# Scanning two states at once across two PSUM banks in a selective-scan kernel

### What does this kernel compute?

```python
u = jax.nn.silu(conv(u))
dt, Bm, Cm = jnp.split(x_dbl, [DT_RANK, DT_RANK + D_STATE], axis=-1)
dt = jax.nn.softplus(jnp.einsum('blr,dr->bld', dt, dt_proj_w) + dt_proj_b)
A = -jnp.exp(A_log)
def step(h, inputs):
    dt_t, B_t, C_t, u_t = inputs
    dA = jnp.exp(dt_t[:, :, None] * A)
    h = dA * h + (dt_t * u_t)[:, :, None] * B_t[:, None, :]
    y = jnp.einsum('bdn,bn->bd', h, C_t)
    return (h, y)
y = ys + u * D
y = y * jax.nn.silu(z)
return jnp.einsum('bld,ed->ble', y, out_proj_w)
```

### What was edited?

A scan now runs over two slots in one instruction: 770 elements, which are twice one carry column and 384 positions. The decays of a pair lie end to end over the seam of two PSUM banks, with a zero column ahead of each, so that the scan starts afresh from the carry held in the driving term's own first column. The driving terms are written into the state tile h, and the scan writes over them. h has two copies, and a third part that holds the C products and the token's state. ScalarE copies the last column of a tile into the first column of the next (carry), in two pieces. The decay ring becomes two pairs in four banks, in place of three single banks; B on PSUM has one bank in place of two. VectorE and GpSimd make two B products each per tile, of four slots, and the silu block stands behind decay 5 in place of decay 6.

```diff
-DA_RING = 3
-SILU_AT = 6
+J = N // 2
+RESET = 127
+SILU_AT = 5
...
-        dbu = sb("dbu", [P, 10, T])
-        dbp = sb("dbp", [P, 6, T])
-        h = sb("h", [P, N, T + 1])
-        hc = sb("hc", [P, 2 * Q, T])
+        h = sb("h", [P, 3, N, T + 1])
+        hc = h[:, 2, 0:2 * Q, 0:T]
+        of_token = h[:, 2, :, T]
...
-        def da(r, c):
-            return bank((r * N + c) % DA_RING)
-
-        def b_ps(r, k):
-            return bank(3 + (r + k) % 2)
-
-        y_ps, ua_ps, zb_ps = bank(5), bank(6), bank(7)
+        flat = ps[:].rearrange("p b t -> p (b t)")
+
+        def da(c):
+
+            at = 1024 * (c // 2 % 2) + (RESET + 1 if c % 2 == 0 else 512 + 1)
+            return flat[:, at:at + T]
+
+        def da_pair(j):
+
+            at = 1024 * (j % 2) + RESET
+            return flat[:, at:at + 2 * (T + 1)]
+
+        def h_pair(r, j):
+            return h[:, r, 2 * j:2 * j + 2, :].rearrange("p c t -> p (c t)")
+
+        def driven(r, k):
+            return h[:, r, Q * k:Q * k + Q, 1:T + 1]
+
+        b_ps, y_ps, ua_ps, zb_ps = bank(4), bank(5), bank(6), bank(7)
...
             def decay(t, r, p, c):
-                at = r * N + c
                 if c == 0:
                     act.wait_ge(s_dw[r], 64 * (p + 1))
-                if at < DA_RING:
-                    wait(act, sem["scan"], 2 * N * p + (-1, 0, -2)[at])
+                if c % 2 == 0:
+                    wait(act, sem["scan"], J * t + c // 2 - 1)
+                nc.scalar.activation(da(c), dwq[:, r, c % Q, 0, :], ACT.Exp, scale=negA[:, 0, c:c + 1]
+                                     ).then_inc(sem["da"], 1)
+
+            def carry(r, p, groups):
+
+                k0, k1 = groups
+                act.wait_ge(sem["scan"], J * (2 * p + r) + 2 * k1)
...
+                nc.scalar.copy(h[:, 1 - r, Q * k0:Q * k1, 0], last).then_inc(sem["carry"], 1)
...
                 for c in range(N):
                     decay(t, r, p, c)
+                    if c == 3 and not (isinstance(t, int) and t == 0):
+                        carry(1 - r, p + r - 1, (Q - 1, Q))
+                    if c == N - 1 and more:
+                        carry(r, p, (0, Q - 1))
...
+            def scan(t, r, j):
+                k = j // 2
+                dve.wait_ge(sem["da"], t * N + 2 * j + 2)
...
+                nc.vector.tensor_tensor_scan(h_pair(r, j), da_pair(j), h_pair(r, j), 0.0, ALU.mult, ALU.add
                                              ).then_inc(sem["scan"], 1)
...
+            def tile(t, r, p, last):
+                for j in range(J):
+                    scan(t, r, j)
                     if j == 0 and not last:
                         times_u(t + 1, 1 - r, [(s_dw_row[r], 16 * (p + 1))])
-                    scan(t, 2 * j + 1, slot)
-                    if not (isinstance(t, int) and t == 0):
-                        if j == 1:
+                    if j == 1:
+                        times_b(t, r, p, 1)
+                        if not (isinstance(t, int) and t == 0):
                             gate(t - 1, 1 - r)
+                    if j == 6 and not last:
+                        times_b(t + 1, 1 - r, p + r, 0)
...
             def tile(t, r, p, last):
-                times_b(t, r, p, 0)
-                for k in range(Q):
+                times_b(t, r, p, 2)
+                times_c(t, r, p, 0)
+                times_b(t, r, p, 3)
+                for k in range(1, Q):
                     times_c(t, r, p, k)
-                    if k < 2:
-                        times_b(t, r, p, k + 1)
```

More of the change, by code:

```diff
@@ L259, in mamba @@
         sem = {k: new(f"{L}_{k}") for k in
-               ("u_in z_in u zs bc dt_in bc_out abs relu e f g l dt dt_out w b dbu dbu_p da scan carry hc skip y yz out "
-                "res").split()}
+               ("u_in z_in u zs bc dt_in bc_out abs relu e f g l dt dt_out w b dbu dbu_p da scan first carry hc skip y yz "
+                "out res").split()}
         tsem = {k: new(f"{L}_tok_{k}") for k in ("abs", "relu", "e", "f", "g", "l", "sum", "w")}
-        s_tok, s_fold, s_negA = new(f"{L}_tok"), new(f"{L}_fold"), new(f"{L}_negA")
+        s_tok, s_fold, s_negA, s_zero = new(f"{L}_tok"), new(f"{L}_fold"), new(f"{L}_negA"), new(f"{L}_zero")
         s_cb_row = [new(f"{L}_cb_stored{r}") for r in range(2)]
@@ L310, in spread @@
         def spread(v):
-            return v.unsqueeze(1).to_broadcast([P, 2, T])
+            return v.unsqueeze(1).to_broadcast([P, Q, T])
         block = ctx.enter_context(nc.Block())
+        tok_ps = ps[:, 2, 256:257]
         @block.tensor
@@ L355, in spread_b @@
             def spread_b(t, r, k):
-                wait(pe, sem["dbu"], 5 * t + (-1, 0, 2)[k])
-                nc.tensor.matmul(b_ps(r, k), w_b[:, k, :], u[:, r, :], start=True, stop=True).then_inc(sem["b"], 1)
+                wait(pe, sem["dbu"], 2 * t + k)
+                nc.tensor.matmul(b_ps, w_b[:, k, :], u[:, r, :], start=True, stop=True).then_inc(sem["b"], 1)
             def skip(t, r):
@@ L390, in _ @@
             project_bc(0, 0)
-            nc.tensor.matmul(bank(4, 1), w_dt[:], tok[:, 0:1], start=True, stop=True).then_inc(s_tok, 1)
+            pe.wait_ge(s_zero, 4)
+            nc.tensor.matmul(tok_ps, w_dt[:], tok[:, 0:1], start=True, stop=True).then_inc(s_tok, 1)
             for k in range(Q):
@@ L403, in _ @@
             mm.then_inc(s_tok, 1)
-            spread_b(0, 0, 1)
             add_relu(1)
@@ L411, in tile @@
                 first = isinstance(t, int) and t == 0
-                spread_b(t, r, 2)
+                spread_b(t, r, 1)
                 if more == 2:
@@ L442, in tile @@
                     add_log(t + 2)
-                if more:
-                    spread_b(t + 1, 1 - r, 1)
                 sum_y(t, r, 2)
@@ L500, in decay @@
             def decay(t, r, p, c):
-                at = r * N + c
                 if c == 0:
                     act.wait_ge(s_dw[r], 64 * (p + 1))
-                if at < DA_RING:
-                    wait(act, sem["scan"], 2 * N * p + (-1, 0, -2)[at])
-                else:
-                    act.wait_ge(sem["scan"], 2 * N * p + at - DA_RING + 1)
-                nc.scalar.activation(da(r, c), dwq[:, r, c % Q, 0, :], ACT.Exp, scale=negA[:, 0, c:c + 1]
-                                     ).then_inc(sem["da"], 1)
+                if c % 2 == 0:
[5 more added lines that the diff above has]
+                act.wait_ge(sem["scan"], J * (2 * p + r) + 2 * k1)
+                if r == 0:
+                    last = h[:, 0, Q * k0:Q * k1, T]
+                else:
+                    q = p + 1
+                    last = h[:, 2 - (q % (TPB // 2) + 1) // 2, Q * k0:Q * k1, T] if isinstance(q, int) else \
+                        h[:, bass.ds(2 - (q % (TPB // 2) + 1) // 2, 1), Q * k0:Q * k1, T].rearrange("p o c -> p (o c)")
+                nc.scalar.copy(h[:, 1 - r, Q * k0:Q * k1, 0], last).then_inc(sem["carry"], 1)
             nc.scalar.preload_act_table_set(EXP_LN)
@@ L531, in _ @@
             of_tok = softplus_heads(nc, act, tsem, {k: tok[:, 2 + q:3 + q] for q, k in enumerate("arefgl")},
-                                    bank(4, 1), par("dt_b"), 0)
+                                    tok_ps, par("dt_b"), 0)
             act.wait_ge(s_negA, 4)
@@ L544, in _ @@
             act.wait_ge(s_negA, 4)
+            act.wait_ge(s_zero, 4)
             def tile(t, r, p, more):
@@ L582, in _, with times_b @@
         def _(dve):
-            def times_b(t, r, p, k, i):
-                dve.wait_ge(sem["b"], 3 * t + k + 1)
-                if k == 0 and i == 0:
+            def times_b(t, r, p, k):
+                dve.wait_ge(sem["b"], 2 * t + k + 1)
+                if k == 0:
                     dve.wait_ge(s_dw[r], 64 * (p + 1))
[L587 to L596, removed]
-                else:
[L598 to L603, removed]
+                    wait(dve, sem["carry"], 2 * t - 3)
+                wait(dve, sem["hc"], Q * (t - 2) + k + 1)
+                nc.vector.tensor_tensor(driven(r, k), dwq[:, r, :, 1, :], spread(b_ps), ALU.mult).then_inc(sem["dbu"], 1)
+            def scan(t, r, j):
+                k = j // 2
+                dve.wait_ge(sem["da"], t * N + 2 * j + 2)
+                if k < 2:
+                    dve.wait_ge(sem["dbu"], 2 * t + k + 1)
+                else:
+                    dve.wait_ge(sem["dbu_p"], 2 * t + k - 1)
+                if j == 0:
+                    wait(dve, sem["carry"], 2 * t - 1)
+                if j == 2 * (Q - 1):
+                    wait(dve, sem["carry"], 2 * t)
+                nc.vector.tensor_tensor_scan(h_pair(r, j), da_pair(j), h_pair(r, j), 0.0, ALU.mult, ALU.add
                                              ).then_inc(sem["scan"], 1)
@@ L622, in _ @@
             nc.vector.tensor_scalar(minus[:], ident[:], -1.0, None, ALU.mult).then_inc(s_fold, 1)
+            dve.wait_ge(s_tok, 4)
+            for j in range(2):
+                nc.vector.memset(da_pair(j)[:, 0:1], 0.0).then_inc(s_zero, 1)
```

(45 more changed lines are left out.)

### What does the profiler show before the change?

The page is one execution under the profiler, slowest core; times in us unless marked ns, Lnnn a source line. Parts: engine busy times, 40 slices in busy tenths (PEclk is TensorE's granted clock), DMA queues, the critical chain, the costliest instruction groups (busy, mean ns, idle before and its releaser), DMA issues. The chain is left out here.

```text
span 1915.9 us, 28795 instructions
## 1 busy us (share of the span) xinstructions
PE 1484.0 (77%) x7968; PEld 1006.8 (53%) x7969; DVE 1308.0 (68%) x1797; ACT 933.9 (49%) x1743; POOL 1126.9 (59%) x788
## 2 busy tenths in 40 slices
PE   7677778777755699999946777777778662899993
PEld 4343343333324699999934334334334232899992
DVE  2899999999966322222243999999999957444443
ACT  5677777777743111111135777777777641001102
POOL 0688888888860344444301888888888830455540
PEclk9889989989857799999978898998998876899996
DMA  2866766776639011111044766776676543111114
GB/s 104 185 135 157 160 148 141 160 155 142 150 81 369 27 35 36 38 36 33 31 130 92 160 149 141 160 161 136 154 162 149 132 196 117 45 49 44 49 41 157
DMA packets 76253, 227.36 MB, mean 119 GB/s; under 512 B 11952, under 2 KB 27696, under 8 KB 66736
## 3 DMA queue, kind: packets, MB, share of 16 engines
q1 hardware_dynamic: 67952, 204.27, 43.2%
q0 software_dynamic: 8256, 22.56, 3.6%
HBM read 187.78 MB, written 38.99 MB: 118 GB/s over the span
## 5 line engine op out<-in xcount | busy, mean ns | idle before, releaser
L668 POOL TENSOR_TENSOR L_hc<-L_h,L_cbq 128x1536 f32<-128x1536 f32 x192 | 608.6, 3170 | 142.1 <-DVE L_h L602 142.1
L508 ACT ACTIVATE ps<-L_dwq,L_negA 128x384 f32<-128x384 f32 x768 | 428.7, 576 | 168.6 <-DVE L_h L602 154.7
L602 DVE TENSOR_TENSOR_SCAN L_h<-ps,L_h,L_dbu 128x384 f32<-128x384 f32 x480 | 468.3, 1005 | 2.8 <-ACT ps L508 0.8
L367 PE MATMUL ps<-L_hc,same 128*32 128x384 f32 x1536 | 229.4, 584 | 145.2 <-POOL L_hc L668 145.1
L602 DVE TENSOR_TENSOR_SCAN L_h<-ps,L_h,L_dbp 128x384 f32<-128x384 f32 x288 | 277.1, 1004 | 29.1 <-ACT ps L508 29.1
L678 POOL TENSOR_TENSOR L_dbp<-L_dwq,L_cbq 128x768 f32<-128x768 f32 x144 | 262.4, 1822 | 32.6 <-DMA L_cbq<-cb_rows 32.6
L589 DVE TENSOR_TENSOR L_dbu<-L_dwq,ps 128x768 f32<-128x768 f32 x240 | 223.4, 932 | 14.3 <-DMA L_dwq<-dw_rows 14.3
L1148 DVE COPY Xn<-L_w 128x2048 f32 x86 | 107.3, 1249 | 118.0 <-PE ps L1098 109.2
L1131 ACT ACTIVATE L0e_hT<-ps 128x512 f32<-128x512 f32 x86 | 51.4, 597 | 267.4 <-PE ps L1098 267.4
L367 PEld LDWEIGHTS ps<-L_hc,same 128*32 128x32 f32 x1536 | 43.6, 116 | 247.2 <-POOL L_hc L668 205.0
L1098 PE MATMUL ps<-L0e_xT,Xn 128*128 128x128 f32 x1376 | 159.7, 278 | 2.8 <-DVE Xn L1148 2.8
(11 more groups left out here) (279 smaller groups left out, 2151.3 us busy)
## 6 DMA issues: line engine op xcount, KB each, us to landing
L_dwq<-dw_rows SPq DMA_DIRECT2D x192, 384.0 KB, 6.2
L_cbq<-cb_rows SPq DMA_DIRECT2D x192, 288.0 KB, 10.8
dw_rows<-L_dw SPq DMA_DIRECT2D x48, 384.0 KB, 2.3
L_w<-in_up SPq DMA_DIRECT2D x16, 1024.0 KB, 12.2
L_w<-in_down SPq DMA_DIRECT2D x8, 1024.0 KB, 26.4
tok_rows<-Xn SPq DMA_DIRECT2D x6, 768.0 KB, 13.1
L0s_got<-results SPq DMA_DIRECT2D x18, 256.0 KB, 2.8
L1s_got<-results SPq DMA_DIRECT2D x18, 256.0 KB, 3.0
```

What stands on the lines that cost most here:

```text
L367: mm = nc.tensor.matmul(y_ps[g * QW:(g + 1) * QW, :], same[:, 0:QW], hc[:, (k % 2) * Q + g, :], start=False, stop=(k == Q - 1))
L508: nc.scalar.activation(da(r, c), dwq[:, r, c % Q, 0, :], ACT.Exp, scale=negA[:, 0, c:c + 1]).then_inc(sem["da"], 1)
L602: nc.vector.tensor_tensor_scan(h[:, c, 0:T], da(t % 2 if isinstance(t, int) else int(slot is None), c), dbu[:, c, :] if c < 10 else dbp[:, ...
L668: nc.gpsimd.tensor_tensor(hc[:, at:at + Q, :], h[:, Q * k:Q * k + Q, 0:T], cbq[:, r, k, :].unsqueeze(1).to_broadcast([P, Q, T]), ALU.mult) ...
```

### What were the times without the change?

| what | value |
|---|---|
| time, median of 3 runs | 1919.38 us (1918.28 to 1919.89) |
| profiled execution, from first to last instruction | 1915.9 us |
| busy TensorE | 1484.0 us (77%) |
| busy VectorE | 1308.0 us (68%) |
| busy GpSimd | 1126.9 us (59%) |
| busy ScalarE | 933.9 us (49%) |
| mean granted TensorE clock | 0.887 of full speed |

### What did the forecast say?

The prediction took VectorE to bound the kernel before and ScalarE's decays the changed one: 8.6 + 5.3 + 6.9 with 0.1 of handing over, 20.9 us a tile, 15 us more over 48 tiles, 1934 us, range 1893 to 1962.

### Did it help?

Change in run time: +7.1%.

The changed kernel takes 2055.9 us (median of 4 runs, 2051.5 to 2056.2) beside 1918.9 us for the kernel before in the same comparison: ratio 1.071, 95% interval 1.069 to 1.073, about 137 us more. The forecast had the sign and missed the size: it expected 15 us more.

The account below looks back on a forecast made before the run.

Parts of the forecast that it names:

- the sign: Whole kernel: slower rather than faster, 1934 us predicted, with chance 0.58 for slower by over 0.2%.
- VectorE's instructions get cheaper: VectorE in the scan stage: pair scan about 1.8 us, product of 1536 about 1.74, work from about 20 to 18.2 us a tile.
- less fixed cost: VectorE's scans and products: an estimated 0.12 to 0.2 us of each instruction is fixed, and the change removes some.
- ScalarE's silu block becomes the limit: ScalarE's decays behind the silu block: VectorE's gain turns into waiting, the tile 0.3 us longer, 15 us over 48 tiles.
- only three pair scans can run before it ends: Decay ring of two pairs: six decays done ahead of the silu block, not seven, so three scans before it ends.
- from the first of them to scan 5: ScalarE behind the silu block: eleven operations at 0.5 us stand before decay 12, 5.3 us.
- from scan 5 to the end of the tile: VectorE at the tile's end: scans 5, 6 and 7 and one product, 6.9 us.
- the time at which the first decay behind the silu block starts: ScalarE, after z_in and the silu block: the first decay behind it starts about 8.6 us into the tile.
- the 20.9 forecast: Changed kernel's tile: 8.6 + 5.3 + 6.9 with 0.1 of handing over, 20.9 us.
- the 6.1 us from the last C product's start to the end of z_in: TensorE ahead of the silu block: z_in follows the previous tile's last C product, 6.1 us from that product's start.
- The tile of the kernel before: Scan stage before the change: about 20.6 us a tile, from 34 GpSimd instructions at seven a tile.
- GpSimd free at 19.0 us a tile: GpSimd in each tile: six operations of 3.17 us, 19.0 us, still under the period.

### Why the change is slower, and where the forecast failed

The main cause is waiting, not work. VectorE's busy time falls (1308.0 to 1208.7 us), but its idle time ahead of scans goes from 32 to 270.5 us, nearly all of it waiting for ScalarE's decays. The change closes loops of waits through engines that run their steps in the program's order, and TensorE loses its clock behind some of these waits. Two parts of the change do that, and runs size them. With single scans and waits by slot in place of pairs, all else as changed, the kernel took 1974.3 us and not 2055.9: 82 us belong to the pairing (the run also puts times_u, VectorE's product of the next tile's dt with u, back behind a single scan). With only the B products split 8 and 8 in the kernel before, it took 1970.5 us and not 1919.1: 51 us belong to the split. If the two simply add, they make 133 of the 137 us, and little is left for the carries, the ring and the place of the silu block, which no run took alone.

That the pair scans and the split need not cost this is shown by four small edits that leave both as they are. Two move one step of ScalarE: take_dt, its copy of the next tile's dt out of PSUM, moved behind decay 1 took 49 us off, and the silu block moved behind decay 7 took 44 us off. The third, five unread matmuls per tile that keep TensorE's clock up, took 76 us off. These overlap: together they took 99 us off. With the copy of the output rows (take_x) moved behind the last decay as well, the kernel took 1897.2 us, 159 us less than the changed kernel and 1.05% faster than the kernel before (0.988 to 0.991). The kernel before never got the unread matmuls or the moved take_x, so that 1% is not shown to come from scanning pairs.

Point by point:

- The forecast that VectorE's instructions get cheaper was right in its numbers. A pair scan was put at about 1.8 us and took 1.757; the wide product was put at 1.74 and took 1.729. The reason given, less fixed cost, is the smaller part of the saving. By busy time the pairing itself saves 14 us (687.7 for single scans in the changed form, 673.5 for pairs) and the wider product 13 (179.3 to 166.0 us for eight slots). The new form of the scan saves 58 (745.4 to 687.7), and two slots' B products moved to GpSimd save 44 (223.4 to 179.3). These groups overlap in time, so they do not add to VectorE's 99 us.
- The forecast that ScalarE's silu block becomes the limit, because only three pair scans can run before it ends, was right in kind. The decays behind it cost what was said: from the first of them to scan 5 it was 5.3 us as forecast, and from scan 5 to the end of the tile 7.25 us against 6.9.
- The step that failed is the time at which the first decay behind the silu block starts. It was put at 8.6 us into the tile and came at 11.3 (331.03 against the previous scan's end at 319.73). That term alone carries 2.7 of the 2.9 us by which the tile (23.75 us) is longer than the 20.9 forecast. The forecast took the 6.1 us from the last C product's start to the end of z_in from the kernel before. In the changed kernel it is 8.6 us (319.81 to 328.37), for two reasons. TensorE has u_in, a projection for the tile after next, ahead of the last sum_y and z_in, and u_in waits for times_u, which now stands behind a whole pair scan that itself waits 1.05 us for decay 1, behind take_dt. And behind that wait TensorE is granted 0.50 to 0.59 of its clock: the two parts of u_in take 1.49 and 1.59 us and not 0.91 and 1.24, and sum_y takes 1.51 and not 0.85. These differences add to about 1.6 of the 2.5 us (an estimate from the durations).
- The tile of the kernel before was put at 20.6 us, from instructions counted over 100 us. Between two silu_z it is 20.8 us, so the forecast tile of 20.9 is longer by 0.1 us and not by 0.3. That the forecast had the sign right rests on a margin smaller than this error.
- The forecast took a B product on GpSimd at the C product's 3.17 us and called GpSimd free at 19.0 us a tile. It took 3.44 us, and its place counted more than its size: two of them ahead of the second C product delay that product, TensorE's sum and projection behind it, take_x, and ScalarE's last decay. Moving take_x behind that decay gave back 30 of the 51 us with the split alone; GpSimd did the same work in both.
- What the remaining 22 us of the split are is not shown: in the trace take_dt waits for TensorE's steps behind the same late C product, and TensorE's clock is lower as well (0.868 and 0.888 over the run).

The half clock comes with the waits, and it is a large part of the loss: the unread matmuls alone took 76 of the 137 us off. The steps that run at half clock in the changed kernel ran at 1.00 before, and the stretches at 0.50 follow waits of 2.1 and 4.3 us. The kernel before loses its clock as well, 0.53 behind a wait of 1.57 us, on other steps. The Trainium skill's page "TensorE: Matmul & The Clock Gate", section "What's actually happening", says that the throttled state is the default and that activity releases it; the rows agree, with 0.50 behind waits and a mean of 0.98 over 100 us with the unread matmuls.

### What carries over to other kernels?

When instructions are made coarser, check what each of the other engines has in its queue between the pieces that are now waited for together: here one copy ahead of the second decay of a pair cost 49 us, and one ahead of the last decay 60 us once the other edits were in. Before crediting a wider instruction with saved fixed cost, compare it with the narrow one in the same form: here pairing took VectorE's busy time on scans only from 687.7 to 673.5 us. Take a chain's length from the kernel before only if every wait on it stays the same; a step of another engine that moves by one coarse instruction moves everything behind it in TensorE's order. And a wait made a little longer can lengthen the work behind it too, if TensorE loses its clock there.

### What did the runs show of the hardware?

- A scan of 770 elements takes 1.757 us and one of 385 takes 0.944 in the same form, so about 2.11 ns an element ((1757 - 944) / 385) and 0.13 us fixed (estimates from the two durations). The Trainium skill's page "VectorE: DVE Perf Modes", section "The TRN2 errata", says that operations reading SBUF pay a fixed latency per instruction, so that a large tile pays it once; the trace agrees only in part, with 0.13 us by the durations but less when scans follow one another: 768 single scans were busy 687.7 us and 384 pairs 673.5, which is 0.04 us a pair.
- A scan of 384 with a separate output and an initial value from SBUF took 1.005 us in the kernel before, longer than the 0.944 us of the 385 elements in place with the constant 0.0. Which of the two differences does it was not tried.
- GpSimd's B product of 1536 elements takes 3.44 us and its C product of the same size 3.17.
- TensorE was granted half its clock behind a wait of 2.08 us in the changed kernel and 0.53 behind one of 1.57 us in the kernel before. With five unread matmuls per tile in these waits of the changed kernel, the mean clock from 200 to 300 us was 0.98 and not 0.86.
